# A new order of the opening products, and filler passes on zeros, in a two-layer expert kernel

**Profile.** The page is one execution under the profiler, slowest core; times in us unless marked ns, Lnnn a source line. Parts: engine busy times, 40 slices in busy tenths (PEclk is TensorE's granted clock), DMA queues, the critical chain, the costliest instruction groups (busy, mean ns, idle before and its releaser), DMA issues.

```text
span 99.8 us, 3220 instructions
## 1 busy us (share of the span) xinstructions
PE 92.8 (93%) x768; PEld 88.2 (88%) x768; DVE 71.5 (72%) x277; ACT 67.8 (68%) x207; POOL 65.8 (66%) x134
## 2 busy tenths in 40 slices
PE   3979999999999999999999999999999999999930
PEld 3766767999889999999999999999999999999920
DVE  1157395969551998697928955298968998888891
ACT  0645676783778689958895777949975756856710
POOL 4008956499899389949990899239925994924460
PEclk9999999999999999999999999999999999999999
DMA  1999999999999977697774341634466433030311
GB/s 56 274 300 337 223 346 386 314 340 434 434 352 315 246 223 240 163 296 244 231 224 119 99 117 38 183 111 118 119 188 181 146 105 105 0 105 7 105 49 56
DMA packets 18310, 19.78 MB, mean 198 GB/s; under 512 B 1651, under 2 KB 13171, under 8 KB 18163
## 3 DMA queue, kind: packets, MB, share of 16 engines
q1 hardware_dynamic: 17856, 19.29, 62.9%
q10 hardware_dynamic: 434, 0.27, 1.1%
HBM read 17.45 MB, written 2.10 MB: 196 GB/s over the span
## 4 chain that ended last, share of the span: by engine, by line
PE 80%; DVE 8%; DMA 4%; issue 2%; POOL 1%; SPq 1%; POOLq 1%; ACT 0%; DVEq 0%; ACTq 0%
PE p_hid L473 26%; PE p_out L496 25%; PE p_last L446 7%; PE p_lo L399 5%; DMA tok<-in_x_dram 4%; PE p_t L462 3%; PE p_t L381 2%; PE p_lo L420 2%; PE p_hi L407 2%; PE p_lo L421 1%; DVE tok L803 1%; DVE stats L749 1%; PE p_lo L434 1%; SPq L225 1%; PE p_out L399 1%
## 5 line engine op out<-in xcount | busy, mean ns | idle before, releaser
L651 ACT ACTIVATE hidT<-p_hid,b_hid 128x128 f32<-128x128 f32 x128 | 36.3, 389 | 8.8 <-PE p_hid L473 8.7
L473 PE MATMUL p_hid<-x1T,w_hid 128*128 128x128 f32 x256 | 33.9, 275 | 0.0
L473 PEld LDWEIGHTS p_hid<-x1T,w_hid 128*128 128x128 f32 x256 | 31.1, 192 | 0.1
L496 PE MATMUL p_out<-wo_sb,hidT 128*128 x200 | 26.5, 275 | 0.0
L496 PEld LDWEIGHTS p_out<-wo_sb,hidT 128*128 128x128 f32 x200 | 24.3, 192 | 0.0
L284 POOL TENSOR_TENSOR tok<-tok,b_last 128x128 f32<-128x128 f32 x32 | 13.5, 456 | 5.9 <-DMA b_last<-in_rows_dram 5.9
L310 POOL TENSOR_TENSOR tok<-tok,bo_row 128x128 f32<-128x128 f32 x32 | 14.0, 468 | 0.0
L803 DVE SCALAR_TENSOR_TENSOR tok<-tok,mv,g_row 128x128 f32<-128x128 f32 x31 | 13.8, 483 | 0.1
L763 DVE TENSOR_TENSOR tok<-p_last,tok 128x512 f32<-128x512 f32 x7 | 4.8, 687 | 9.3 <-PE p_last L446 6.5
L319 POOL TENSOR_TENSOR rstd<-var,minus_half 128x2 f32<-128x2 f32 x14 | 10.1, 720 | 2.0
L782 DVE TENSOR_SCALAR n_tok<-tok,mv,rstd 128x128 f32<-128x128 f32 x28 | 9.0, 385 | 3.1 <-POOL rstd L291 3.1
(11 more groups left out here) (104 smaller groups left out, 127.9 us busy)
## 6 DMA issues: line engine op xcount, KB each, us to landing
w_hid<-in_wi_dram SPq DMA_DIRECT2D x32, 256.0 KB, 3.8
wo_sb<-in_wo_dram SPq DMA_DIRECT2D x1, 2048.0 KB, 11.1
tok<-in_x_dram SPq DMA_DIRECT2D x7, 256.0 KB, 4.8
out_dram<-tok SPq DMA_DIRECT2D x7, 256.0 KB, 2.3
w_first<-in_w_dram SPq DMA_DIRECT2D x20, 64.0 KB, 3.9
wo_early<-in_wo_dram SPq DMA_DIRECT2D x4, 256.0 KB, 6.7
bo_row<-in_rows_dram SPq DMA_DIRECT2D x1, 512.0 KB, 7.0
g_row<-in_rows_dram SPq DMA_DIRECT2D x1, 512.0 KB, 5.3
```

What stands on the lines that cost most here:

```text
L473: mm = nc.tensor.matmul(p_hid[i % 2][:, k, :], w_hid[:, i % SLOTS, k * P:(k + 1) * P], x1T[:, i, :], start=True, stop=True)
L496: mm = nc.tensor.matmul(out_at, hidT[:, i % 2, k, :], second, start=(k == 0 and i < N - 1), stop=(k == KI - 1))
L651: nc.scalar.activation(hidT[:, i % 2, k, :], p_hid[i % 2][:, k, :], ACT.Gelu, bias=b_hid[:, bass.ds(e, 1), k]).then_inc(hidT_ready, 1)
```

**Timings so far.**

| what | value |
|---|---|
| median of 3 runs | 102.77 us (101.47 to 103.53) |
| the profiled execution's own time | 101.93 us |
| its span in the profile | 99.8 us |
| TensorE matmul (PE) busy | 92.8 us, 93% of the span |
| VectorE (DVE) / ScalarE (ACT) / GpSimd (POOL) busy | 71.5 / 67.8 / 65.8 us |
| chain that ended last | PE 80%, DVE 8%, DMA 4%, issue 2% |

**Task.**

```python
def layer0(x, condition):                      # x: 32 sequences of 128 tokens x 128
    out_nr  = gelu(x @ w1_nr  + b1_nr)  @ w2_nr  + b2_nr
    out_tsr = gelu(x @ w1_tsr + b1_tsr) @ w2_tsr + b2_tsr
    h = gelu(x @ w1_sr + b1_sr)                # 256 wide: a low and a high half
    out_sr  = gelu(h @ w2_sr + b2_sr) @ w3_sr + b3_sr
    out = select(condition, [out_nr, out_tsr, out_sr, 0])   # one branch per sequence
    return layernorm(x + out) * gamma + beta

def layer1(x, e):                              # e: one of 8 experts per sequence
    h = gelu(x @ Wi[e] + bi[e])                # 512 wide
    return layernorm(h @ Wo[e] + bo[e] + x) * g[e] + be[e]
```

**Modification.** TensorE's filler passes multiply a tile of zeros that VectorE sets, 6 and two single ones in place of 12 transposes of the identity. In TensorE's list, group 0's first and high products come ahead of group 1's transposes; group 0's middle product comes ahead of group 1's first product and all of group 2's transposes; group 1's high product comes behind group 0's last product; group 3's transposes come behind `hidden(1)`, and `output(0)` ahead of group 2's middle product. Group 1's `xT` is copied by VectorE instead of ScalarE. ScalarE does group 1's last gelu ahead of group 2's gelus, and GpSimd adds group 2's last bias behind the first two inversions. Two sets of loads are issued earlier.

```diff
--- before.py
+++ after.py
@@ -46,6 +46,7 @@
             return ctx.enter_context(nc.semaphore(name))
 
         ident = sb("ident", [P, P])
+        nought = sb("nought", [P, P])
         raw_idx = sb("raw_idx", [1, 2, N], I32)
         idx_tmp = sb("idx_tmp", [1, 2, N], I32)
         branch = sb("branch", [1, N], I32)
@@ -125,6 +126,7 @@
         rows_loaded = sem("rows_loaded")
         zeroed = sem("zeroed")
         ident_made = sem("ident_made")
+        nought_made = sem("nought_made")
         idx_step = sem("idx_step")
         idx_ready = sem("idx_ready")
         b_fin_ready = sem("b_fin_ready")
@@ -232,9 +234,9 @@
             ex = load_w_hid(0, 2)
             sp.dma_start(b_hid[:], b_hid_dram).then_inc(b_hid_loaded, 16)
             load_x(3)
+            load_wo_early(0, ex)
             sp.dma_start(flat(gb0_row[:]), row(rows0, 3 * H, 2 * H)).then_inc(gb0_loaded, 16)
             sp.dma_start(flat(bo_row[:]), row(rows1, 0, E * H)).then_inc(bo_loaded, 16)
-            load_wo_early(0, ex)
             ex = load_w_hid(2, 2)
             load_wo_early(2, ex)
             load_w_first(3)
@@ -242,9 +244,9 @@
                 sp.dma_start(flat(t[:]), row(rows1, (k + 1) * E * H, E * H)).then_inc(rows_loaded, 16)
             load_x(4)
             load_w_hid(4, 2)
+            load_w_first(4)
             sp.dma_start(wo_sb[:], wo).then_inc(wo_loaded, 16)
             load_w_hid(6, 2)
-            load_w_first(4)
             load_x(5)
             load_w_first(5)
             load_x(6)
@@ -330,9 +332,9 @@
             pool.wait_ge(b_last_loaded, 16)
             add_last_bias(0)
             add_last_bias(1)
-            add_last_bias(2)
             invert_deviation0_of_pair(0)
             invert_deviation0_of_pair(1)
+            add_last_bias(2)
             pool.wait_ge(gb0_loaded, 16)
             residual(0)
             invert_deviation0(1)
@@ -384,11 +386,11 @@
                 if seqs[-1] == G - 1:
                     mm.then_inc(xT_done, 2)
 
-            def first_product(n):
-                if n in (2, 3):
-                    pe.wait_ge(xT_copied_by_dve, n - 1)
+            def first_product(n, after_mid=False):
+                if n in (1, 2, 3):
+                    pe.wait_ge(xT_copied_by_dve, n)
                 elif n > 0:
-                    pe.wait_ge(xT_copied, 4 if n == 1 else 2 * n - 2)
+                    pe.wait_ge(xT_copied, 2 * n - 4)
                 if n >= 3:
                     pe.wait_ge(w_first_loaded[n % 3], 16 * G * (n // 3))
                 for j in range(G):
@@ -397,14 +399,20 @@
                     if n < 3:
                         pe.wait_ge(w_first_copied, n * G + j + 1)
                     mm = nc.tensor.matmul(at_lo[n][:, j, :], w_first[:, n % 3, j, :], xT[:, n % 2, j, :], start=True, stop=True)
+                    if after_mid and j == 0:
+                        mm.then_inc(mid_passed, 1)
                 mm.then_inc(first_done, 1)
 
-            def high_product(n):
+            def high_product(n, after_mid=False):
                 if n == 0:
                     pe.wait_ge(w_hi_loaded, 16)
                 if n >= 2:
                     pe.wait_ge(hi_ready, n if n > 2 else 1)
-                nc.tensor.matmul(flat(at_hi[n][:]), w_in[:, 3, :], flat(xT[:, n % 2]), start=True, stop=True).then_inc(hi_done, 1)
+                seqs = slice(0, G)
+                if after_mid:
+                    nc.tensor.matmul(at_hi[n][:, 0, :], w_in[:, 3, :], xT[:, n % 2, 0, :], start=True, stop=True).then_inc(mid_passed, 1)
+                    seqs = slice(1, G)
+                nc.tensor.matmul(flat(at_hi[n][:, seqs]), w_in[:, 3, :], flat(xT[:, n % 2, seqs]), start=True, stop=True).then_inc(hi_done, 1)
 
             def load_tile_experts(g):
                 return load_values(pe, f"pe_ex{g % 2}_", expert_of, g * G, G, E - 1)[1]
@@ -502,42 +510,44 @@
 
             def keep_warm(count):
                 for _ in range(count):
-                    nc.tensor.transpose(p_last[:, 0, :], ident[:], ident[:])
-
+                    nc.tensor.matmul(p_last[:, 0, :], nought[:], nought[:], start=True, stop=True)
+
+            pe.wait_ge(nought_made, 1)
+            keep_warm(6)
             pe.wait_ge(ident_made, 1)
-            keep_warm(12)
-            transpose_x0(0)
             pe.wait_ge(idx_ready, 1)
             c0, br0 = load_branches(0)
+            transpose_x0(0)
+            keep_warm(1)
             transpose_x0(1)
+            keep_warm(1)
             c1, br1 = load_branches(1)
-            transpose_x(1)
             pe.wait_ge(w_in_loaded, 16)
             first_product(0)
             high_product(0)
-            first_product(1)
-            transpose_x(2, range(0, 2))
+            transpose_x(1)
             pe.wait_ge(w_mid_loaded, 16)
             mid_product(0, c0)
-            transpose_x(2, range(2, 4), after_mid=True)
-            high_product(1)
+            first_product(1, after_mid=True)
+            transpose_x(2)
             pe.wait_ge(w_last_loaded, 16)
             pe.wait_ge(zeroed, ZEROED)
             last_product(0, br0)
+            high_product(1)
             first_product(2)
-            c2, br2 = load_branches(2)
-            high_product(2)
             mid_product(1, c1)
-            transpose_x(3, after_mid=True)
+            high_product(2, after_mid=True)
             transpose_n0(0)
             last_product(1, br1)
+            c2, br2 = load_branches(2)
             hidden(0)
             transpose_n0(1)
             hidden(1)
+            transpose_x(3)
+            output(0, None)
             mid_product(2, c2)
-            output(0, None, after_mid=True)
             c3, br3 = load_branches(3)
-            hidden(2)
+            hidden(2, after_mid=True)
             output(1, None)
             last_product(2, br2)
             hidden(3)
@@ -553,7 +563,7 @@
             next_ex = load_tile_experts(1)
             next_branches = load_branches(4)
             last_product(3, br3)
-            pe.wait_ge(xT_copied, 6)
+            pe.wait_ge(xT_copied, 4)
             transpose_n(2)
             for g in range(1, NG):
                 n = g + LEAD
@@ -569,7 +579,7 @@
                         transpose_x(n + 1)
                     high_and_middle_around(n, 2, c, lambda alone: output(i + 1, ex[1], for_hi=alone))
                     if n + 1 < NG:
-                        pe.wait_ge(xT_copied, 2 * n)
+                        pe.wait_ge(xT_copied, 2 * n - 2)
                     else:
                         pe.wait_ge(x1T_copied, 2 * n - 2)
                     transpose_n(n - 1)
@@ -653,7 +663,6 @@
 
             copy_xT0(0)
             copy_xT0(1)
-            copy_xT(1)
             act.wait_ge(cols0_loaded, 16)
             gelu_lo(0)
             gelu_hi(0)
@@ -662,14 +671,14 @@
             gelu_fin(0)
             gelu_lo(1)
             gelu_hi(1)
-            gelu_lo(2)
-            gelu_hi(2)
             gelu_fin(1)
             copy_x1T0(0)
+            gelu_lo(2)
             act.wait_ge(b_hid_loaded, 16)
             _, ex = load_values(act, "act_ex", expert_of, 0, G, E - 1)
             gelu_hidden(0, ex[0])
             copy_x1T0(1)
+            gelu_hi(2)
             gelu_hidden(1, ex[1])
             gelu_fin(2)
             gelu_hidden(2, ex[2])
@@ -713,6 +722,7 @@
 
         @block.vector
         def _(dve):
+            nc.vector.memset(nought[:], 0.0).then_inc(nought_made, 1)
             dve.wait_ge(idx_loaded, 16)
             nc.vector.tensor_scalar(idx_tmp[:, 0, :], raw_idx[:, 0, :], 0, 8, ALU.is_lt, ALU.mult).then_inc(idx_step, 1)
             nc.vector.tensor_scalar(idx_tmp[:, 1, :], raw_idx[:, 1, :], 0, E, ALU.is_lt, ALU.mult).then_inc(idx_step, 1)
@@ -734,7 +744,8 @@
 
             def copy_xT(n):
                 dve.wait_ge(xT_done, 2 * n + 2)
-                dve.wait_ge(hi_done, n - 1)
+                if n > 1:
+                    dve.wait_ge(hi_done, n - 1)
                 nc.vector.tensor_copy(xT[:, n % 2], at_xT[n][:]).then_inc(xT_copied_by_dve, 1)
 
             def add_branch0(p):
@@ -827,6 +838,7 @@
             nc.vector.tensor_copy(b_fin[:, 0:2], cols0[:, 0:2]).then_inc(b_fin_ready, 1)
             nc.vector.tensor_copy(b_fin[:, 2:4], cols0[:, MID:MID + 2]).then_inc(b_fin_ready, 1)
             copy_w_first(2)
+            copy_xT(1)
             copy_xT(2)
             add_branch0(0)
             measure0(0)
```

**Estimate beforehand.** TensorE was taken to bound the kernel almost from the first product. A 0.88 us delay, less something for a shorter copy, gave 0.65 us; 102.77 + 0.65 gave about 103.4 us, between 101.9 and 104.5.

**Effect.** Run time went up by 1.7%.

| | kernel before | changed kernel |
|---|---|---|
| median, first timing | 102.48 us (101.47 to 103.53, 4 runs) | 103.46 us (103.07 to 103.85, 4 runs) |
| ratio, first timing | | 1.0167 (95% interval 1.0127 to 1.0206) |
| median, second timing | 103.27 us (101.72 to 104.03, 19 runs) | 103.29 us (103.04 to 103.61, 10 runs) |
| ratio, second timing | | 1.0105 (1.0067 to 1.0144) |
| profiled execution's own time / span | 101.93 / 99.8 us | 103.59 / 101.8 us |

The changed kernel is slower, by 1.0 to 1.7%; the second interval lies within 2%, the first reaches a little over it. The ratios leave out executions over 1.5% above the fastest of the same kernel, and that matters here: the plain medians of the second timing are equal because 10 of the 19 executions of the kernel before are such long ones (the last experiment shows a long one), and without them its median is 102.38 us.

A forecast was written before the change was run, and what follows sets the result against it.

The forecast's parts named there:

- TensorE bounds the kernel from about 6 us on, so a gap in the opening isn't made up: Whole run: TensorE is busy from about 6 to 95 us, so the change can only win in the opening.
- Group 0's first products come earlier: Opening: no longer behind group 1's transposes, they follow weight copies ending at 6.36 us; first gelu some tenths of a microsecond earlier.
- Group 1's first product can't start before 10.30 us, behind VectorE's copies: Opening: its input waits for VectorE's weight copies from 7.87 us, 1.74 us long, then a 0.69 us group copy.
- TensorE is 0.88 us behind from there, and being full can't catch up: After group 1's first product: 11.19 + 0.22 against 10.53 us before, a delay of 0.88 us that stays.
- VectorE's two group copies could hold back the first branch add: Group 0's normalisation: strongest way to slower, 1.4 us more idle TensorE, 105.0 us; slower by over 2% given 0.13.
- 102.77 + 0.65 = 103.4 us: Whole kernel: time before of 102.77 us plus a net loss of 0.65 us gives the forecast time.
- the two terms: The forecast sum's parts: 102.77 us for the kernel before and 0.65 us of added cost.
- the 0.65: Opening: net cost in us, taken from the 0.88 us delay less something for a shorter copy.

The follow-up runs named there:

- the last experiment: Three kernels: kernel before with only the change's load order, 102.62 us; changed kernel with the old load order, 104.11 us; kernel before again, traced at 103.18 us.

**Why the forecast met the time, and where its reason failed.**

The main cause: the change puts group 1's high product behind group 0's last product, and group 2's high product behind group 1's middle product. Group 1's middle product has no matmul with this data, only four branch tests, which TensorE's instruction stream passes in 1.33 us once ScalarE's gelu of the high half is done. With the new order that gelu ends at 14.14 us instead of 13.19, and no matmul is left to run during the tests: TensorE stands idle for 1.17 us, and ScalarE's last gelu of the group, the copy behind it and the first hidden product all come later (18.05 for 16.79 us). By group 3's first product the changed kernel is 2.12 us behind. With the tests taken out alone it was 0.66 us behind there, so 1.46 us hang on the tests; the first hidden product started at 16.59 us, and the kernel took 102.53 us. With the high product of group 1 alone put back it was 1.22 us behind, the idle time was 0.27 us, and the kernel took 102.82 us. The change as it is took 103.46 us and, timed again, 103.29. The rest is shown less well: with all of TensorE's order put back up to the second hidden product the kernel was still 0.64 us behind at group 3's first product, with a wait of 0.54 us for a gelu that ScalarE's new order does later; no run tried that order apart.

Point by point:

- *TensorE bounds the kernel from about 6 us on, so a gap in the opening isn't made up.* Held: at group 3's first product the changed kernel is 2.12 us behind, at the last matmul group 1.97 us.
- *Group 0's first products come earlier.* Held: the first one starts at 5.89 us instead of 6.62, the gelu behind it at 7.12 instead of 7.77, and the middle product at 9.18 instead of 9.83.
- *Group 1's first product can't start before 10.30 us, behind VectorE's copies.* The durations held (1.75 and 0.68 us for 1.74 and 0.69), the start was 10.06 us. But the copy was hardly what it waited for, 0.18 us; the wait is the 0.86 us ahead of the middle product, for the gelu of the high half. In five other traces with this opening there was no wait for the copy.
- *TensorE is 0.88 us behind from there, and being full can't catch up.* This is the step that failed. Some of the amount was there: at group 2's first product, ahead of which both kernels have done the same work, the changed kernel is 0.74 us behind (13.25 for 12.51 us). But the waits of 0.86 + 0.18 = 1.04 us did not set it alone: with the opening alone put back they were gone, and group 2's first product started at 13.22 us, group 3's at 27.19 instead of 27.23. In their place stood 0.65 us of waiting for group 0's last gelu, which starts at 10.76 us there, at 10.69 us in the changed kernel and at 10.90 us before; group 1's high product, which used to fill that time, now stands behind it. The two delays hide each other: with that high product alone put back, group 2's first product started at 13.12 us, and with the opening and the rest of TensorE's order put back as well, at 12.12 us. And TensorE was not full from there on: the larger stall, at the four tests, came 4 us later. The forecast read rows only, and skipped tests leave none.
- *VectorE's two group copies could hold back the first branch add.* They didn't: it starts at 12.30 us, 12.26 before.
- *102.77 + 0.65 = 103.4 us.* The time was 103.46, and that is luck: the two terms were off in opposite ways. The cost was about 2 us in the traces, three times the 0.65, and the start of the sum, a median of three executions of before, lies 0.84 us above the execution that was traced (101.93 us). The kernel before has longer executions, and in one of 103.18 us TensorE waited 1.06 us for group 4's weights; the shortest of each timing lie at 101.4 to 101.7 us.

From the gelu's end to the next TensorE work behind the tests the traces show 1.32 to 1.42 us, and 0.10 us with the tests taken out, so about 0.31 us for each test. On such tests, the Trainium skill ("Advanced Engine Details and Errata", section "Control Flow Timing") puts a compare-and-branch at about 108 ns; four would be 0.43 us by it, an estimate. The measurement is about three times that, and it decides; which part of a skipped block takes the time no run shows. With group 1's high product alone put back, the tests pass from 13.12 to 14.44 us while the queued first product of group 2 runs from 13.12 to 14.18 us. The Trainium skill ("Perfetto Trace Analysis", section "Sequencer Loop") says that the sequencer pushes engine instructions into a queue and starts executing control instructions in microcode. The traces agree.

**What to carry to other kernels.**

Count the instructions that leave no row: a chain of branch tests behind a semaphore wait costs time of its own (1.33 us for four here), which TensorE can hide only while matmuls are queued ahead of it. Then ask what each wait in a full engine's stream releases on the others: taking out 1.04 us of idle time alone gave nothing here, because a second delay lay behind the first, and filling the 1.17 us with another product gave nothing either, because the next stage hung on when the tests were over. A base whose executions spread over 2 us (101.47 to 103.53 us) should be looked at with two traces before one adds to it.

**What the runs showed of the hardware.**

Four skipped branch tests on TensorE take 1.32 to 1.42 us from the end of the gelu that releases the wait ahead of them to the next TensorE work behind them (1.34 in the kernel before, 1.33 in the change, 1.32 with the opening back and with group 1's high product back, 1.42 in the change with group 2's high product ahead of them), and 0.10 us is left when they are taken out. The kernel before has executions between 101.4 and 105.5 us on the same data; in one of 103.18 us a late load of a group's first weights (64 KB each), asked for behind a load of 2 MB, made 1.06 us of that, at a granted clock of 1.00 in that stretch.
